# Two line buffers of a spectral stage that change roles from batch to batch

## The edit

Instead of ya and yb there are two buffers of yb's size, and the loops over the four batches become loops over two turns of two batches. In even batches the first buffer plays ya and the second yb, in odd batches the other way round. The spectrum buffer z of a batch is thus the line buffer of the next one. The load of batch 0 is issued right behind the two constant loads, ahead of the wait for the mixing matrices. The load of batch b + 1 is issued when the last inverse product of batch b has read z, ahead of the stores of batch b on the same queue. The semaphore batch_free goes; out_free takes its place and keeps VectorE from writing its work buffer, which overlaps out, before the stores of the previous batch have landed. The instructions of each engine are otherwise the same, with ya, yb and z taken from the batch's parity.

```diff
     with Scope(nc, "sg") as s:
-        ya = s.sb("ya", [128, n * n])
-        yb = s.sb("yb", [128, 2 * NK * n])
+        y = [s.sb(f"y{i}", [128, 2 * NK * n]) for i in range(2)]
...
         y_out = s.sems("y_out0 y_out1")
-        edge_out, passed, batch_free = s.sems("edge_out passed batch_free")
+        edge_out, passed, out_free = s.sems("edge_out passed out_free")
...
-        z = yb[:].rearrange("p (c s) -> p c s", s=2 * NK)
+        def buffers(par):
+
+            return y[par], y[1 - par], y[1 - par][:].rearrange("p (c s) -> p c s", s=2 * NK)
...
         def _(sp):
             for dst, src in ((dft[:], d["dft"]), (w12, d["w12"])):
                 sp.dma_start(dst, src).then_inc(w_in, 16)
+            def load(b):
+                sp.dma_start(y[b % 2][:, 0:n * n], d["ys"][:, b:b + 1].rearrange("p o w c -> p (o w c)")).then_inc(y_in, 16)
+            load(0)
             sp.wait_ge(mix_kept, 11)
 
-            with sp.Fori(0, B) as b:
-
-                sp.wait_ge(batch_free, b + 1)
-                sp.dma_start(ya[:], d["ys"][:, bass.ds(b, 1)].rearrange("p o w c -> p (o w c)")).then_inc(y_in, 16)
+            for b in range(B):
+                if b + 1 < B:
+                    sp.wait_ge(inv_ready, b * fours + fours)
+                    load(b + 1)
                 for i in range(2, fours + 2):
                     half = i % 2
                     sp.wait_ge(fin_done, b * fours + i - 1)
@@ -1083,8 +1087,8 @@
                         sp.dma_start(d["y2s"][:, bass.ds(b * (n + 2) + n + 1, 1), :], out[:, 1, 3:4]
                                      ).then_inc(edge_out, 16)
                         wait_alone(sp, edge_out, b * 32 + 32, passed)
-                for half in range(2):
-                    wait_alone(sp, y_out[half], b * (8 * fours) + 8 * fours, passed)
+                wait_alone(sp, y_out[0], b * (8 * fours) + 8 * fours, passed)
+                wait_alone(sp, y_out[1], b * (8 * fours) + 8 * fours, out_free)
...
-            with pe.Fori(0, B) as b:
-                pe.wait_ge(y_in, b * 16 + 16)
...
+            with pe.Fori(0, B // 2) as turn:
+                for par in range(2):
+                    b = turn * 2 + par
+                    ya, yb, z = buffers(par)
+                    pe.wait_ge(y_in, b * 16 + 16)
...
+        def evacuate(eng, copy, e, b, yb):
...
-            dve.sem_inc(batch_free, 1)
...
-                wait_alone(dve, fin_done, b * fours + fours, batch_free)
+            dve.sem_inc(out_free, 1)
+            with dve.Fori(0, B // 2) as turn:
+                for par in range(2):
+                    b = turn * 2 + par
+                    ya, yb, z = buffers(par)
...
+                        dve.wait_ge(mixed, b * fpairs + j + 1)
+                        if j == 0:
+                            dve.wait_ge(out_free, b + 1)
+                        if j:
+                            dve.wait_ge(prod_ready, b * fpairs + j)
...
```

More of the change, by code:

```diff
@@ L1100, in _ @@
             pe.wait_ge(mix_kept, 11)
-            with pe.Fori(0, B) as b:
-                pe.wait_ge(y_in, b * 16 + 16)
[L1105 to L1136, removed]
-                        if i >= 2:
[L1138 to L1173, removed]
@@ L1175, in evacuate @@
-        def evacuate(eng, copy, e, b):
+            with pe.Fori(0, B // 2) as turn:
[3 more added lines that the diff above has]
+                    pe.wait_ge(y_in, b * 16 + 16)
+                    for i in range(fours):
+                        if i >= 4:
+                            pe.wait_ge(t_kept[i % 2], b * (fours // 2) + i // 2 - 1)
+                        for h in range(4):
+                            m = nc.tensor.transpose(pb[i % 4][:, h * n:(h + 1) * n], ya[:, 4 * i + h:n * n:n], g["iden"][:])
+                        m.then_inc(t_ready, 1)
+                    for e in range(2):
+                        pe.wait_ge(t_kept[e], b * (fours // 2) + fours // 2)
+                    for i in range(fours):
+                        if i >= 4:
+                            pe.wait_ge(rows_kept[i % 2], b * (fours // 2) + i // 2 - 1)
+                        for c in range(4):
+                            m = mm(pb[4 + i % 4][:, c * n:(c + 1) * n], line(yb, 4 * i + c), RW, start=True, stop=True)
+                        m.then_inc(rows_ready, 1)
+                    for e in range(2):
+                        pe.wait_ge(rows_kept[e], b * (fours // 2) + fours // 2)
+                    for j in range(fpairs + 1):
+                        if j < fpairs:
+                            if j >= 2:
+                                pe.wait_ge(f_kept, b * fpairs + j - 1)
+                            for u, freq in enumerate(range(2 * j, min(2 * j + 2, NK))):
+                                o = pb[j % 2][:, u * 2 * n:(u + 1) * 2 * n]
+                                both = 0 < freq < last
+                                m = mm(o, line(q, re_slot(freq)), CS, start=True, stop=not both)
+                                if both:
+                                    m = mm(o, line(q, im_slot(freq)), SC, start=False, stop=True)
+                            m.then_inc(f_ready, 1)
+                        if j:
+                            i = j - 1
+                            pe.wait_ge(f_kept, b * fpairs + i + 1)
+                            if i >= 2:
+                                pe.wait_ge(prod_ready, b * fpairs + i - 1)
+                            live = min(2, NK - 2 * i)
+                            for u in range(2 * live):
+                                nc.tensor.transpose(pb[2 + i % 2][:, u * n:(u + 1) * n], f[:, i % 2, u * n:(u + 1) * n], g["iden"][:])
+                            for u in range(live):
+                                o = pb[4 + i % 2][:, u * 2 * n:(u + 1) * 2 * n]
+                                mm(o, f[:, i % 2, 2 * u * n:(2 * u + 1) * n], mixm[:, 0:2 * n], start=True, stop=False)
+                                m = mm(o, f[:, i % 2, (2 * u + 1) * n:(2 * u + 2) * n], mixm[:, 2 * n:4 * n],
+                                       start=False, stop=True)
+                            m.then_inc(mixed, 1)
+                    pe.wait_ge(z_ready, b * fpairs + fpairs)
+                    for i in range(fours):
+                        if i >= 2:
+                            for e in range(2):
+                                pe.wait_ge(inv_kept[e], b * fours + i - 1)
+                        for c in range(4):
+                            ch = 4 * i + c
+                            mm(pb[i % 2][:, c * n:(c + 1) * n], z[:, ch, 0:n], C_, start=True, stop=True)
+                        for c in range(4):
+                            ch = 4 * i + c
+                            m = mm(pb[2 + i % 2][:, c * n:(c + 1) * n], z[:, ch, 2:n + 2], S_,
+                                   start=True, stop=True)
+                        m.then_inc(inv_ready, 1)
+                    for e in range(2):
+                        pe.wait_ge(inv_kept[e], b * fours + fours)
+                    for i in range(fours):
+                        if i >= 2:
+                            pe.wait_ge(fin_kept, b * fours + i - 1)
+                        for h in range(4):
+                            row = 4 * i + h
+                            o = pb[4 + i % 2][:, h * n:(h + 1) * n]
+                            mm(o, line(ya, row), B1, start=True, stop=False)
+                            m = mm(o, line(q, row), B2, start=False, stop=True)
+                        m.then_inc(fin_ready, 1)
@@ L1185, in _ @@
         def _(act):
[L1186 to L1196, removed]
+            with act.Fori(0, B // 2) as turn:
+                for par in range(2):
+                    b = turn * 2 + par
+                    ya, yb, z = buffers(par)
+                    evacuate(act, nc.scalar.copy, 0, b, yb)
+                    for j in range(fpairs):
+                        act.wait_ge(f_ready, b * fpairs + j + 1)
+                        if j >= 2:
+                            act.wait_ge(mixed, b * fpairs + j - 1)
+                        w = min(2, NK - 2 * j) * 2 * n
+                        nc.scalar.copy(f[:, j % 2, 0:w], pb[j % 2][:, 0:w]).then_inc(f_kept, 1)
+                    for i in range(fours):
+                        act.wait_ge(inv_ready, b * fours + i + 1)
+                        nc.scalar.copy(turned(ya, i), by_line(pb[i % 2])).then_inc(inv_kept[0], 1)
         @block.vector
@@ L1218, in _ @@
             chain(v.tensor_copy(bias[:, 1, 1], bias[:, 0, 1]))
-            dve.sem_inc(batch_free, 1)
[L1221 to L1238, removed]
-                    v.scalar_tensor_tensor(gv[:, 0:live, 0], gv[:, 0:live, 0], 1.0, cv[:, 0:live, 0], ALU.add, ALU.subtract)
-                    v.tensor_tensor(gv[:, 0:live, 1], gv[:, 0:live, 1], cv[:, 0:live, 1], ALU.subtract
-                                    ).then_inc(g_done, 1)
-                    dve.wait_ge(g_done, done + 3)
-                    if j >= 2:
-                        dve.wait_ge(z_ready, b * fpairs + j - 1)
```

(89 more changed lines are left out.)

## The computation

```python
def _L1_conv_ref(x, w1, b1, w2, b2):
    def spectral_gating(y, w1, b1, w2, b2):
        B, C, H2, W2 = y.shape
        nb, bs = (w1.shape[1], w1.shape[2])
        f = jnp.fft.rfft2(y, axes=(2, 3), norm='ortho')
        ...
        o1r = jnp.einsum('bkihw,kio->bkohw', xr, w1[0]) - jnp.einsum('bkihw,kio->bkohw', xi, w1[1]) + ...
        ...
        o2r = softshrink(o2r, LAMBD)
        o2i = softshrink(o2i, LAMBD)
        g = (o2r + 1j * o2i).reshape(B, C, Hh, Wf)
        z = g * f
        out = jnp.fft.irfft2(z, s=(H2, W2), axes=(2, 3), norm='ortho')
        return out + y
    B, C, H, W = x.shape
    ...
    y = xr.max(axis=(3, 5)) + xr.mean(axis=(3, 5))
    y = spectral_gating(y, w1, b1, w2, b2)
    y = jax.image.resize(y, (B, C, H, W), method='bilinear')
    return y + bias

# --- layer 0: linear attention, then a sigmoid recurrence over the tokens
x = x + _L0_conv_ref(_ln_c(x), ...)
t = t + _L0_ffn_ref(_ln_t(t), ...)
# --- layer 1: the spectral gating above, then a layer of experts
x = x + _L1_conv_ref(_ln_c(x), ...)
t = t + _L1_ffn_ref(_ln_t(t), ...)
```

## The kernel as it stood

| what | before |
|---|---|
| median of three runs | 9362.83 us |
| the profiled execution's own time | 9374.82 us |
| its span | 9373.1 us |
| TensorE busy | 7630.5 us (81%) |
| VectorE busy | 6866.7 us (73%) |
| ScalarE busy | 6034.7 us (64%) |
| GpSimd busy | 4418.4 us (47%) |
| granted TensorE clock, mean | 0.92 |
| DMA queue 1 (hardware) | 1431.82 MB, 56.7% of 16 engines |

### Profiler output for the unedited kernel

How to read it: one execution, slowest core, us unless ns; L and a number is a source line. 1 busy time by engine, 2 the same in 40 slices (tenths; PEclk the granted TensorE clock), 3 DMA queues, 4 the chain that set the end, 5 groups by cost and what they waited for, 6 DMA issues and landing times. The chain is left out here.

```text
span 9373.1 us, 126584 instructions
## 1 busy us (share of the span) xinstructions
PE 7630.5 (81%) x30318; PEld 4652.1 (50%) x30318; DVE 6866.7 (73%) x12520; ACT 6034.7 (64%) x10599; POOL 4418.4 (47%) x3798
## 2 busy tenths in 40 slices
PE   6899999999999997988888878988978888882200
PEld 4566666666666665444444367877833333331100
DVE  4788888888888887899999864764678888882100
ACT  3789998999989997888888811111167777771000
POOL 1677777777777773777777720220200000001456
PEclk9999999999999998999999989999999999996555
DMA  4467666666666667666666511011088888886442
GB/s 147 90 117 125 117 125 116 122 116 125 114 121 118 125 117 179 251 253 271 258 267 262 214 59 74 23 52 74 24 247 273 274 278 277 273 279 168 3 2 1
DMA packets 1203190, 1436.73 MB, mean 153 GB/s; under 512 B 260401, under 2 KB 1115185, under 8 KB 1165233
## 3 DMA queue, kind: packets, MB, share of 16 engines
q1 hardware_dynamic: 1081170, 1431.82, 56.7%
q10 hardware_dynamic: 99232, 0.46, 1.4%
q0 software_dynamic: 22528, 1.44, 0.4%
HBM read 692.53 MB, written 740.45 MB: 153 GB/s over the span
## 5 line engine op out<-in xcount | busy, mean ns | idle before, releaser
L418 POOL TENSOR_TENSOR ap_x_low<-ap_x,ap_x_high 128x512 fp32r<-128x512 f32 x512 | 666.0, 1301 | 592.8 <-DVE ap_x_high L85 592.8
L1864 POOL DMA_INDIRECT ea_xg<-s_x3t,ea_rowi x32 | 29.2, 913 | 1819.0 <-DVE ea_em L1810 1807.6
L994 POOL TENSOR_TENSOR rn_xr<-rn_xr,rn_xn 128x512 f32<-128x512 f32 x512 | 649.4, 1272 | 420.0 <-DVE rn_xn L905 420.0
L434 POOL TENSOR_TENSOR ap_x_low<-ap_x,ap_x_high 128x512 fp32r<-128x512 f32 x512 | 769.2, 1503 | 51.6 <-DVE ap_x_high L85 51.6
L1379 PE MATMUL es_pc<-es_x,g_cen 128*128 128x512 f32 x1024 | 586.2, 655 | 200.4 <-DVE es_x L1469 200.1
L93 PE MATMUL ap_pc<-ap_x_low,g_cen_high 128*128 128x512 f32 x1024 | 619.0, 605 | 125.2 <-POOL ap_x_low L434 123.3
L85 DVE CAST ap_x_high<-ap_x 128x512 fp32r<-128x512 f32 x1024 | 629.8, 615 | 68.8 <-DMA ap_x<-in_x 58.7
L412 POOL TENSOR_TENSOR ap_qm_low<-ap_qe,ap_qm_high 128x512 fp32r<-128x512 f32 x512 | 654.2, 1278 | 41.0
L788 PE MATMUL rn_pv<-rn_wy,g_VT 128*128 128x256 f32 x2160 | 550.7, 418 | 132.3 <-DVE rn_xn L905 115.3
L557 DVE SCALAR_TENSOR_TENSOR ap_qe<-ap_qe,ap_qs 128x512 f32<-128x512 f32 x512 | 637.0, 1244 | 4.1 <-ACT ap_qs L521 4.1
L989 POOL TENSOR_TENSOR rn_xr<-rn_xr,rn_wy 128x2048 f32<-128x2048 f32 x128 | 580.6, 4570 | 100.5 <-ACT rn_wy L944 100.5
(11 more groups left out here) (256 smaller groups left out, 22186.4 us busy)
## 6 DMA issues: line engine op xcount, KB each, us to landing
rn_wy<-s_wxs SPq DMA_DIRECT2D x34, 4096.0 KB, 15.9
ap_x<-in_x SPq DMA_DIRECT2D x64, 2048.0 KB, 9.1
s_x1s<-ap_x SPq DMA_DIRECT2D x64, 2048.0 KB, 22.1
s_wxs<-ap_wx SPq DMA_DIRECT2D x64, 2048.0 KB, 17.0
rn_xr<-s_x1s SPq DMA_DIRECT2D x32, 4096.0 KB, 12.2
s_rs<-rn_xr SPq DMA_DIRECT2D x32, 4096.0 KB, 11.5
es_rr<-s_rs SPq DMA_DIRECT2D x64, 2048.0 KB, 22.8
out_dram<-es_x SPq DMA_DIRECT2D x64, 2048.0 KB, 27.5
```

Source lines behind the costliest of these rows:

```text
L418: nc.gpsimd.tensor_tensor(by_windows(x1_low, slot), tile_of(x1, slot), by_windows(x1_high, slot), ALU.subtract).then_inc(low1_ready, 1)
L434: nc.gpsimd.tensor_tensor(x_low[:, slot % 4], x_line(slot), x_high[:, slot % 4], ALU.subtract).then_inc(low_ready, 1)
L994: t(flat(xr, half)[:, c], flat(xr, half)[:, c], xn[:, u % 4], ALU.add).then_inc(r_ready, 1)
```

## Expected

TensorE was taken to set the spectral stage's pace, except while waiting for lines at batch starts. Three boundaries at 27.7 - 16 = 12 us plus about 10 us for the first load: 9362.8 - 46 = 9317 us, range 9272 to 9337 us.

## On the chip

The edit hardly moved the run time (-0.23%).

The changed kernel takes 9342.93 us (median of nine runs, 9339.0 to 9357.77) against 9368.48 us for the kernel before in the same timing (nine runs, 9356.35 to 9383.01): a ratio of 0.9977, 95% interval 0.9968 to 0.9986, or about 21 us less (26 us between the medians). It is faster, by about half of what was forecast, and the time lies above the forecast range.

The account below looks back on a forecast made before the run.

Parts of the forecast that it names:

- The first load 11 us earlier gives about 10 us: Start of the spectral stage: the first load, issued right behind the two constant loads, comes 11 us earlier, giving about 10 us.
- The waits for lines, 27.7 us each, come off the path: Start of each batch: TensorE's waits for loaded lines, 110.8 us over four batches, 27.7 us each, leave the path.
- Stores do not overtake the load: Start of the final products: store lands at about 5724 us behind the load; copy three and everything after some 16 us late.
- restart cancel against the old one: TensorE after an idle stretch: it restarts in both kernels, so what that costs was taken to cancel.
- A small transfer is held in the queue behind a large one: Load and store queue: a small load right behind a large one was held 10.93 us before issue, so no overtaking expected.
- The sum: Whole kernel: three boundaries at 12 us give 36 us, the first load about 10 us; 9362.8 - 46 = 9317 us.
- The rest of the kernel stays as it is: Outside the spectral stage: unstated assumption; the forecast has no term for any change there.
- The rival, stores that interleave with the load: Batch boundaries: if stores interleave, nearly all of 3 x 27.7 + 10 us comes back, 9270 us; no separate chance given.
- The rival of no gain: Final products: TensorE takes 20 us more than counted, three boundaries lose 8 us each, 9377 us; no separate chance given.

## Afterwards

### Why the prediction was half right

The direction was right and the size wrong: 46 us were forecast, 21 us (13 to 30) were timed first, 26 us between the medians, and 9342.93 us lies above the range of 9272 to 9337 us. The main cause of the small gain is that each early load holds up the stores of the final products. The load is 128 packets of 64 KB at 2.42 us each in the median, eight for each of 16 DMA engines. The first store, issued 3.8 us behind it, lands 21.0 us later (the next store, with no load ahead of it, took 2.1 us), VectorE waits 19.6 us for it, and the final products of a batch take 80 us instead of 60 us. So of the 28 us of waiting that a boundary between two batches loses, 20 us come back as a new wait. Two runs show it from both sides: with the loads put back behind the stores the final products took their 60 to 62 us again and the gaps of 26 to 29 us returned; with the loads cut into 256 KB pieces between the stores the final products took 68 us, and the spectral stage gained 75.3 us instead of 37.0 us.

The forecast of 9317 us and the 9342.93 us are 26 us apart, in three parts: some 9 us that the spectral stage gained less than forecast, some 11 us that the rest of the kernel took back between the medians, and 6 us because the kernel before, timed nine times, took 9368.48 us and not the 9362.83 us that the forecast started from.

Point by point:

- **The first load 11 us earlier gives about 10 us.** Right. From the issue of the first constant to the first transposes it was 34.6 us and is 25.4 us: 9.2 us.
- **The waits for lines, 27.7 us each, come off the path.** Right. The gaps between a batch's last final product and the next batch's transposes were 28.4, 28.2 and 28.5 us and became 0, 2.5 and 0 us.
- **Stores do not overtake the load, and VectorE's third copy, which needs the first store landed, is some 16 us late at each boundary, with everything behind it.** The mechanism was right, the size was not: this is the step that failed in the spectral stage. The third copy started 22.3 us after the first instead of 4.9 us, 17.4 us late, and the final products of a batch became 20.0 us longer, 59.9 us over three batches where 48 us were counted. The load took 24.1 us to land and not 22.0 us, and TensorE's waits within the final products grew by 53 us over the three batches, 17.7 us each. The other 7 us are TensorE's restart at half clock: after the first of these stalls its pairs of products took 0.63 us instead of 0.39 us until 5712 us. The forecast had let that restart cancel against the old one. In part it did: outside the final products and the gaps the batches became 4.9 us shorter over the stage.
- **A small transfer is held in the queue behind a large one.** The forecast read this from a small load whose issue took 10.93 us right behind a larger one. Here it went otherwise: the store was issued in 0.34 us and then waited behind the load's packets, none of its own starting before the load's last had started. The conclusion, no overtaking, held all the same.
- **The sum.** In the spectral stage 9.2 + 82.6 - 59.9 + 4.9 = 36.8 us, where the trace has 37.0 us and the forecast had 46 us.
- **The rest of the kernel stays as it is.** This was taken for granted, and it failed in the first timing. The stage of small stores at the end, with no edit in it, took 682.8 us in the trace of before and 705.8 us in that of after. With those stores left out of both kernels, the two were 36.7 us apart; timed again as it is, the changed kernel was 35 us faster (22 to 48). The change is thus worth about 37 us, most likely, and the first timing hid part of that; 37 us off the 9368.48 us would have fallen in the range. That the last stage is free of any effect of the change was not settled.
- **The rival, stores that interleave with the load.** The forecast took it as nearly all of the 93 us coming back. Interleaving by itself isn't enough. With the load issued on ScalarE's queue, store packets did move between load packets, about one for one, yet the second store still went out 20.9 us after the first, because each turn of the load lasts 2.42 us and each turn of the store 0.085 us. Most of it came back only with the load in pieces of 2 KB packets behind the stores; how much of that is due to the packets' size and how much to their place was not separated.
- **The rival of no gain, 20 us more in the final products than counted.** They took 4 us more a batch than counted, so no boundary lost.

### What to carry to other kernels

A load moved off one wait can land in front of transfers that another engine waits for within microseconds; before moving it, read how long it fills the DMA engines and who waits for the next landing. A load of long rows that must run beside short, urgent stores is better cut into pieces issued behind them: here that turned a gain of 37 us in the stage into 75 us, where issuing the whole load from a second queue gave 42 us. And when the whole moves by less than the stage that was edited, compare stages between the traces before looking for a cause in the edit.

### What was not expected of the hardware

- Two queues share the DMA engines by turns of a packet, not of a byte. A row of 64 KB in a partition went as one packet of 2.42 us in the median, and a store of 128 packets of 2080 B on one queue ended together with a load of 128 packets of 64 KB on the other: issued 3.9 us behind it, it landed after 20.6 us, the load after 24.3 us.
- Small scattered stores vary from run to run and from chip to chip: the last stage with the same 2048 stores took 651.8 to 705.8 us in six traces, five of them of changed kernels. The median packet of 4 bytes took 9 ns in each, the mean 16.8 to 24.0 ns.
- The same kernel took 9266.77 us on one chip and 9381.54 us on the next; the 115 us between them are some three times what the change itself is worth.
